# The key-only score term of an attention layer: a channel sum on VectorE and 4 matmuls with ones, in place of 24 matmuls

## What was changed

The fixed vector is multiplied into the group norm's scale and offset, which makes the key-only term a sum over the channels of `y` itself. VectorE forms the sum over the four channel blocks on each partition: `key_row`, called between the last rest of the normalized input and the first rest of a key unit. The result, a row of 1024 columns on 128 partitions, is split in high part and rest (`t_row`), and TensorE sums over the partitions with a matrix of ones: 2 matmuls per half, 4 per batch. `tw` and its eight steps in the setup go; one copy makes `ones_r`. The steps that add `t0` stay.

```diff
@@ TensorE
                 for h in range(NH):
                     pe.wait_ge(t_free[h], b * T_BATCH + (T_ROW + 1))
-                    split_mm(tps[h][:], cut(tw, 0, P), cut(xn, h * HALF, (h + 1) * HALF)).then_inc(t_ready[h], 1)
+                    pe.wait_ge(t_sum, (b + 1) * T_STEPS)
+                    for l in range(2):
+                        last = mm(tps[h][:], ones_r[:], t_row[:, l, h * HALF:(h + 1) * HALF], start=l == 0, stop=l == 1)
+                    last.then_inc(t_ready[h], 1)
@@ VectorE, bias_terms
-                dve.wait_ge(p_vec, 5)
-                for k in range(KT):
-                    op.tensor_scalar(tw[:, 0, k, :], ones[:], der[:, TWC, k:k + 1], None, ALU.mult).then_inc(p_vec, 1)
-                dve.wait_ge(p_vec, 5 + KT)
-                for k in range(KT):
-                    op.scalar_tensor_tensor(out=tw[:, 1, k, :], in0=ones[:], scalar=der[:, TWC, k:k + 1],
-                                            in1=tw[:, 0, k, :].bitcast(F32), op0=ALU.mult,
-                                            op1=ALU.subtract).then_inc(p_vec, 1)
+                op.tensor_copy(ones_r[:], ones[:]).then_inc(p_vec, 1)
@@ VectorE
+            def key_row(b):
+
+                done = b * T_STEPS
+                a, c = scale_of(GN_OWN)
+                op.tensor_tensor(gs[:, 10, :], gs[:, a, :], der[:, TWC, :], ALU.mult).then_inc(t_sum, 1)
+                op.tensor_tensor_reduce(out=gs[:, 11, :], in0=gs[:, c, :], in1=der[:, TWC, :], scale=1.0, scalar=0.0,
+                                        op0=ALU.mult, op1=ALU.add, accum_out=t_add[:]).then_inc(t_sum, 1)
+                dve.wait_ge(t_sum, done + 2)
+                op.tensor_scalar(trow[:], y[:, 0, :], gs[:, 10, 0:1], t_add[:], ALU.mult, ALU.add).then_inc(t_sum, 1)
+                for k in range(1, KT):
+                    dve.wait_ge(t_sum, done + 2 + k)
+                    op.scalar_tensor_tensor(out=trow[:], in0=y[:, k, :], scalar=gs[:, 10, k:k + 1], in1=trow[:],
+                                            op0=ALU.mult, op1=ALU.add).then_inc(t_sum, 1)
+                dve.wait_ge(t_sum, done + 2 + KT)
+                op.tensor_scalar(t_row[:, 0, :], trow[:], 1.0, None, ALU.mult).then_inc(t_sum, 1)
+                dve.wait_ge(t_sum, done + 3 + KT)
+                op.tensor_tensor(t_row[:, 1, :], trow[:], t_row[:, 0, :].bitcast(F32), ALU.subtract).then_inc(t_sum, 1)
@@ VectorE, the batch loop
                 for k in range(0, KT, 2):
                     gn_apply_pair(b, GN_OWN, y, k)
+                key_row(b)
                 for c in range(KT):
                     unit = s_unit(b, S_K1 + c)
                     src = filled(unit)
```

More of the change, by code:

```diff
@@ L68 @@
 GN_FIRST, GN_NEXT, GN_OWN = range(3)
+T_STEPS = KT + 4
 A_PRO, A_BATCH = KT, 3 * KT
@@ L140, in attention_blocks @@
         qb = at("qb", [P, 4, N], KT * N, F32R)
+        t_row = at("t_row", [P, 2, N], KT * N, F32R)
         w1_raw = at("w1_raw", [P, KT, 2 * C], KT * N)
@@ L159, in attention_blocks @@
         trow = sb("trow", [P, N])
-        tw = sb("tw", [P, 2, KT, P], F32R)
+        ones_r = sb("ones_r", [P, P], F32R)
+        t_add = sb("t_add", [P, 1])
         otmp = sb("otmp", [P, HALF])
@@ L171, in attention_blocks @@
         mv = sb("mv", [P, KT, 2])
-        gs = sb("gs", [P, 10, KT])
+        gs = sb("gs", [P, 12, KT])
         expo = sb("expo", [P, KT])
@@ L235, in attention_blocks @@
         gn_next = sem("gn_next")
+        t_sum = sem("t_sum")
         next_lo = sem("next_lo")
@@ L682, in _ @@
             product(wv1_raw, wp1_raw)
-            pe.wait_ge(p_vec, 6 + 2 * KT)
+            pe.wait_ge(p_vec, 7)
             by_vector(tps[0][:, 0:KT], wp1_raw, BV1).then_inc(p_mm, 1)
-            pe.wait_ge(p_vec, 7 + 2 * KT)
+            pe.wait_ge(p_vec, 8)
             pe.wait_ge(wqk_in, 32)
@@ L1240, in _ @@
             op.tensor_tensor(der[:, BO0, :], tps[1][:, 0:KT], vec[:, BP0, :], ALU.add).then_inc(p_vec, 1)
-            dve.wait_ge(p_vec, 6 + 2 * KT)
+            dve.wait_ge(p_vec, 7)
             for n in (WQ0, WK0, WP0):
```

## The computation

```python
def _L1_conv_ref(x, gn_gamma, gn_beta, q_w, q_b, k_w, k_b, v_w, v_b, proj_w, proj_b):
    ...
    hn = group_norm(x, gn_gamma, gn_beta)
    q = conv1x1(hn, q_w, q_b).reshape(b, c, h * w)
    k = conv1x1(hn, k_w, k_b).reshape(b, c, h * w)
    v = conv1x1(hn, v_w, v_b).reshape(b, c, h * w)
    scale = jnp.asarray(c, x.dtype) ** (-0.5)
    scores = jnp.einsum('bci,bcj->bij', q, k) * scale
    attn = jax.nn.softmax(scores, axis=-1)
    out = jnp.einsum('bcj,bij->bci', v, attn).reshape(b, c, h, w)
    out = conv1x1(out, proj_w, proj_b)
    return x + out
```

## Where the time went without the edit

| | us |
|---|---|
| median of 3 runs | 3464.3 (3462.0 to 3466.97) |
| profiled execution, its own time | 3462.48 |
| span of the profiled execution | 3460.6 |
| TensorE (PE) busy | 3388.7 (98%) |
| TensorE weight loads (PEld) busy | 2533.8 (73%) |
| VectorE (DVE) busy | 2000.1 (58%) |
| ScalarE (ACT) busy | 1503.6 (43%) |
| GpSimd (POOL) busy | 615.5 (18%) |

### Profiler output for the unedited kernel

How to read it: one execution, slowest core, us unless ns; L and a number is a source line. 1 busy time by engine, 2 the same in 40 slices (tenths; PEclk the granted TensorE clock), 3 DMA queues, 4 the chain that set the end, 5 groups by cost and what they waited for, 6 DMA issues and landing times.

```text
span 3460.6 us, 43285 instructions
## 1 busy us (share of the span) xinstructions
PE 3388.7 (98%) x17224; PEld 2533.8 (73%) x17224; DVE 2000.1 (58%) x2855; ACT 1503.6 (43%) x2363; POOL 615.5 (18%) x411
## 2 busy tenths in 40 slices
PE   8999999999999999999999999999999999999989
PEld 6666886668866688666886678766787667876668
DVE  5577346773567625675356753668436683366643
ACT  1555226542265423654236531466325562255511
POOL 0124002240022400233003320033200241012300
PEclk8999999999999999999999999999999999999999
DMA  9123023230232302223032230322203122132110
GB/s 340 39 85 98 26 69 87 71 110 13 82 86 62 107 16 101 68 68 110 7 113 56 68 107 13 122 50 62 104 16 122 49 62 101 43 98 59 31 46 31
DMA packets 93654, 259.10 MB, mean 75 GB/s; under 512 B 28432, under 2 KB 38928, under 8 KB 83216
## 3 DMA queue, kind: packets, MB, share of 16 engines
q1 hardware_dynamic: 93456, 256.34, 23.8%
HBM read 191.00 MB, written 29.66 MB: 64 GB/s over the span
## 4 chain that ended last, share of the span: by engine, by line
PE 82%; DVE 9%; issue 5%; ACT 4%; DMA 0%; POOL 0%; SPq 0%; POOLq 0%; DVEq 0%; ACTq 0%
PE ops L518 19%; PE sps L562 13%; PE ops L621 12%; PE tps L608 10%; PE sps L598 10%; PE sps L518 8%; PE tps L518 4%; DVE nmax L1101 4%; PE sps L532 2%; PE sps L661 2%; ACT pr L832 2%; DVE osum L1131 1%; PE sps L505 1%; DVE p_odd L1107 1%; DVE kb L1078 1%
## 5 line engine op out<-in xcount | busy, mean ns | idle before, releaser
L832 ACT ACTIVATE pr<-sps,nmax 128x1024 f32<-128x1024 f32 x576 | 642.7, 1116 | 677.9 <-DVE nmax L1101 375.2
L1101 DVE TENSOR_REDUCE nmax<-sps 128x1 f32<-128x1024 f32 x512 | 623.2, 1218 | 126.7 <-PE sps L598 121.2
L608 PE MATMUL tps<-idn,pr 128*128 128x128 f32 x4608 | 610.3, 273 | 31.6 <-DVE p_odd L1107 19.9
L608 PEld LDWEIGHTS tps<-idn,pr 128*128 128x128 f32 x4608 | 533.6, 140 | 130.2 <-DVE p_odd L1107 29.1
L1363 POOL TENSOR_TENSOR kq<-osum,rb 64x512 fp32r<-64x512 f32 x64 | 98.4, 1537 | 1967.9 <-DVE osum L1131 1967.4
L518 PE MATMUL sps<-kq,xn 128*128 128x512 f32 x1536 | 362.8, 393 | 0.0
L518 PEld LDWEIGHTS sps<-kq,xn 128*128 128x128 f32 x1536 | 284.8, 188 | 57.3
L518 PE MATMUL ops<-xn,wqk 128*128 128x512 f32 x1152 | 292.2, 400 | 10.5 <-DVE kb L1078 10.5
L598 PE MATMUL sps<-kb,qb 128*128 128x512 f32 x1024 | 293.1, 408 | 0.0
L598 PE MATMUL sps<-kq 128*128 128x512 f32 x1024 | 284.5, 401 | 3.8 <-ACT pr L832 1.7
L518 PE MATMUL ops<-pt,v 128*128 128x256 f32 (+1 forms) x1536 | 271.4, 337 | 0.0
(11 more groups left out here) (133 smaller groups left out, 4073.1 us busy)
## 6 DMA issues: line engine op xcount, KB each, us to landing
rb<-inverse_sums SPq DMA_DIRECT2D x144, 256.0 KB, 3.7
pt<-m_split SPq DMA_DIRECT2D x16, 2048.0 KB, 10.2
wqk<-wqk_split SPq DMA_DIRECT2D x31, 1024.0 KB, 4.8
kq<-kq SPq DMA_DIRECT2D x64, 256.0 KB, 4.2
y<-in_x SPq DMA_DIRECT2D x8, 2048.0 KB, 8.2
kb<-kb SPq DMA_DIRECT2D x64, 256.0 KB, 4.2
out_x<-y SPq DMA_DIRECT2D x64, 256.0 KB, 2.0
wp<-wp_split SPq DMA_DIRECT2D x30, 512.0 KB, 4.7
```

The source lines that it names most:

```text
L608: last = nc.tensor.transpose(tps[h][:, j * P:(j + 1) * P], pr[:, i % 2, (4 * h + j) * P:(4 * h + j + 1) * P], idn[:])
L832: nc.scalar.activation(pr[:, i % 2, :], sps[unit[0]][:], ACT.Exp, bias=nmax[:, i % 4:i % 4 + 1], accum_out=rsum[:, i // GRP % 2, i % GRP:i ...
L1101: op.tensor_reduce(out=nmax[:, i % 4:i % 4 + 1], in_=src[:], axis=AX.X, op=ALU.max, negate=True).then_inc(maxed, 1)
```

## Timing with the edit

Faster: a run takes 1.1% less time than it did.

The changed kernel takes **3425.91 us** (median of 4 runs, 3421.87 to 3428.42) against 3463.15 us for the kernel before (4 runs, 3460.89 to 3466.97). The ratio is 0.989, 95% interval 0.9873 to 0.9907: 37 us less. The forecast was 3428 us, range 3421 to 3441.

The account below looks back on a forecast made before the run. TensorE, busy 98% of the span with 82% of the chain, was taken as the bound. 36.3 - 0.9 = 35.4 us off 3462.5 gives 3427.1; the median is 1.8 higher, so 3428 us, range 3421 to 3441.

Parts of the forecast that it names:

- What bounds the kernel, and the worth of a matmul: TensorE's unbroken chain at the key-only term: 20 fewer matmuls per batch at 0.2267 us, 36.3 us gained over eight batches.
- The block's price: Nine chained VectorE instructions per batch before key unit 0's rest: 7.14 us plus 0.24 for six waits, 7.4 in all.
- the overrun: Rival, chance 0.10: waits of 0.53 us make VectorE's new steps 10.3 us, late in every batch; 27.3 us gained, 3437.
- The cover: VectorE's 9.56 us idle gap before key unit 0's rest hides the new steps, 2.2 us to spare in seven batches.
- the prediction's rule: At TensorE's third key unit: every microsecond of VectorE work past the gap is a microsecond of TensorE.
- What stood under the 24 matmuls: Eviction of key unit 3, formerly covered by them: 3.8 us margin remains in value unit 0, so no new wait.
- The rival of weight loads: Chance 0.02: TensorE's stream paced by weight loads of 188 ns, 160 giving 30.1 us; 29.2 us gained, 3435 by median.
- The slower case: Chance 0.04: VectorE's sweeps at half rate, steps about 14.5 us, TensorE idle and clock lower; +18.8 us, 3481.
- The step that failed: Last batch, before key unit 0's rest: gap 6.49 us, VectorE's new steps 7.4, so 0.9 us late.
- The sum: Whole kernel: 36.3 us gained on TensorE less 0.9 us late in the last batch, 35.4 us.

Follow-up runs that it names:

- the block alone: Kernel before with the new VectorE steps added and the 24 matmuls left in place, the row unused: 3465.41 us against 3462.73.
- filler: Idle matmuls, results unused, added to the changed kernel in TensorE's waits of the last batch's group norm: 3426.53 us; two variants with key_row moved: 3424.05 and 3425.98.
- the block moved: Changed kernel with the VectorE steps of key_row placed behind the rest of key unit 1, no idle matmuls added: 3428.82 us (one run).

## Review

### Why the prediction was right

*What bounds the kernel, and the worth of a matmul.* Right. 36.3 us were worked out from a pitch of 0.2267 us. The five steps from the second batch to the seventh gave what they should: 4.57 us each with the block, 4.52 without it. Taking 389 ns, the duration in the matmul's own row, would have given 62 us.

*The block's price.* 7.04 us against 7.4. The four sweeps came as priced (0.81 and 1.285 each); the high part took 0.69 us instead of 0.81, the accumulator read 0.08 instead of 0.14. Gaps between dependent steps are 0.03 to 0.04 us, so the overrun that was built on the one 0.53 us row did not happen. In the Trainium skill ("VectorE: DVE Perf Modes", "The DRAIN you can't avoid") a semaphore after each of eight copies cost nothing extra; these gaps agree with it.

*The cover.* Right, and shown from both sides: with the block alone nothing is lost, without it nothing is won, and past the gap the batch takes 2.70 us more with four sweeps added, which the prediction's rule puts at 2.65.

*What stood under the 24 matmuls.* Right. The value units show no new wait, 21.76 us as before.

*The rival of weight loads.* Against it stands 4.57 us for 20 matmuls. The Trainium skill's figure of about 131 ns ("TensorE: Matmul & The Clock Gate", "Back-to-back issue gap") would make 2.62 us of them, as an estimate; 228 ns per matmul is what this change measured.

*The slower case.* It did not come, but its mechanism is real: with eight more sweeps the kernel is 1.2% slower than before, by the wait and by a lower clock, which the prediction put at up to 1.6 us for each such wait; 1.7 were measured.

*The step that failed* is small: "In the last batch the gap is 6.49, so 7.4 is late by 0.9 us." The gap was read from an execution with a short stretch at the low clock, and taken for a fixed number. It depends on when TensorE's clock comes back. In the changed kernel's profile the gap was 7.9 us, with the block alone 7.04 + 0.58 = 7.6; the block was not late, and the last batch lost 25.05 - 23.75 = 1.3 us to the clock instead. That this is near the 0.9 us of the prediction is luck: the loss has another cause.

*The sum.* 35.4 us expected, 36.5 by the two spans, 37 by the medians. In the profiles, eight batches give 36.3, the clock in the last takes 1.3, and in the kernel before the step from the first batch to the second was 1.3 us longer than the others (423.05 against 421.72 us; one wait of 0.9 us for a load stands there, which the changed kernel does not show). The last two were not foreseen and cancel, which is luck too.

### What to carry to other kernels

Work moved from a bound engine to another is free only in a gap that the chain leaves there: find the gap by its idle time and its releaser, and check what stands behind it. Here a gap of 9.6 us took 7.0 for nothing, and each microsecond past the gap was lost on TensorE. Price a removed matmul by the pitch in the chain, not by the duration in its row. And a gap that was read beside a stretch of low clock is not a fixed number.

### What was not expected of the hardware

How long TensorE's clock stays at its lower level after an idle time differs between executions: the last batch's key units begin with about 3 us of it in one and 6 us in another, after the same 4.8 us of idle time. Of the eight profiled executions without a filler, one of each kernel, the short stretch stands in that of the kernel before alone; the others have 5.4 to 6.1 us, and one of them has the kernel before's order on TensorE. The 12 projection matmuls after the 2.29 us of idle time took 3.0 us in five of the eleven executions and 4.4 to 4.6 in six. What sets the one or the other is not shown.

The clock seems to make most of what runs of one kernel differ by, too. The setup runs partly at the lower level, and the first batch's key-only term begins between 386.6 and 393.2 us in the profiled executions whose first batch has no new wait ahead of it. The granted clock from 36 to 60 us shows it, first for the changed kernel, then for the kernel with the block alone:

```profile
36.00:60.00 24.00, 24.00 (x80) 15.24 (x79) 14.68 (x28) 7.02 (x8) 1.01 (x1) 0.78 1.05 364
```

```profile
36.00:60.00 24.00, 24.00 (x75) 16.23 (x75) 14.38 (x33) 6.37 (x7) 1.01 (x1) 0.67 1.05 364
```

These two begin the term at 387.78 and 393.24 us. From the first term to the end, on the other hand, three kernels whose batches should agree (the changed one, the one without the block and the one with the block moved) take 3038.17, 3038.13 and 3038.23 us, while their executions as a whole differ by 2.9 us. The scatter of the first term is 6.6 us, about that of the runs of one kernel (3421.87 to 3428.42), which is why effects of 1 to 3 us had to be read from the profiles by the time from one batch to the next.
